# The fourth pair's output experts of the last batch as three f32r passes, with two issue orders moved

## The diff under test

In the last batch pair 3 is multiplied as three f32r products too. ScalarE rounds its eight experts (`o_hi_4`) and its turned heads between masks of pair 2; VectorE subtracts for the lower parts and makes all eight lower z itself, one after each z. In all batches pair 2 is turned after expert 6 instead of after expert 8, and in head 7 each of the four tile groups of `values` from tile 4 on comes before the scores that it followed. In the prologue ScalarE's exponential of the keys comes ahead of the first rounding of the value experts, GpSimd subtracts the last two value experts before the second `deviation` instead of behind it, and TensorE has six more filler products.

```diff
 LAST_ORDER = (
-    ("values", (0, 1, 2, 3)), ("score", (0, 1)), ("values", (4,)), ("score", (2, 3)), ("values", (5,)), ("score", (4, 5)),
-    ("values", (6,)), ("score", (6, 7)), ("values", (7,)),
+    ("values", (0, 1, 2, 3, 4)), ("score", (0, 1)), ("values", (5,)), ("score", (2, 3)), ("values", (6,)),
+    ("score", (4, 5)), ("values", (7,)), ("score", (6, 7)),
 )
...
+        oT_lo_4 = o_sb[:, :, H - 2:H, :].rearrange("p t h k -> p t (h k)")
+        oT_rounded_4 = v_lo[:, :, (H - 2) * K:H * K]
...
+        def lower_slot_4(e):
+
+            places = (tiles(k_l1[:, 1, :]), tiles(q_hl[:, 0, :]), tiles(p_rounded[:, 0, 2 * N:3 * N]),
+                      tiles(p_rounded[:, 1, P_AT[T] - N:P_AT[T]]))
+            return places[e % 4]
+
+        last_pair = slice((HP - 1) * E, HP * E)
+        o_hi_4 = k_l1[:, 0, :].rearrange("k (e d) -> k e d", d=C)
...
             lower_values(range(2, 6))
+            pool.wait_ge(x1_ready, upto(x1_ready, 1))
+            pool.wait_ge(v_hi_ready, 3)
+            lower_values(range(6, 8))
+            pool.wait_ge(v_lo_ready, 16)
             deviation(1)
             pool.wait_ge(rstd_ready, upto(rstd_ready, 2))
             pool.wait_ge(xn_ready, upto(xn_ready, 2 * T))
-            pool.wait_ge(v_hi_ready, 3)
-            lower_values(range(6, 8))
             keep_x1()
...
                 turned_rounded(1)
-                z_masks(range(7, 16))
+                if last:
+                    nc.scalar.activation(o_hi_4, o_w[:, last_pair, :], ACT.Copy).then_inc(o_hi_4_ready, 1)
+                z_masks(range(7, 14))
+                if last:
+                    act.wait_ge(oT_ps, upto(oT_ps, HP))
+                    nc.scalar.activation(oT_rounded_4, tiles(turned(HP - 1)), ACT.Copy).then_inc(oT_hi_4_ready, 1)
+                z_masks(range(14, 16))
...
+            exp_keys(4)
             act.wait_ge(values_loaded, 16)
             upper_values(slice(0, 2))
-            exp_keys(4)
             exp_queries()
...
-                    v.scalar_tensor_tensor((z_hi if p in SPLIT else z)[:, n % Z_SLOTS, :], chosen(p), float(E - e), turned(p),
+                    if last and n == (HP - 1) * E:
+                        dve.wait_ge(oT_hi_4_ready, 1)
+                    v.scalar_tensor_tensor((z_hi if p in SPLIT or last and p == HP - 1 else z)[:, n % Z_SLOTS, :], chosen(p), float(E - e), turned(p),
                                            ALU.is_equal, ALU.mult).then_inc(z_ready, 1)
+                    if last and n == 14:
+                        dve.wait_ge(o_hi_4_ready, 1)
+                        v.tensor_tensor(o_lo[:, last_pair, :], o_w[:, last_pair, :], o_hi_4.bitcast(f32),
+                                        ALU.subtract).then_inc(o_lo_4_ready, 1)
+                    if last and p == HP - 1:
+                        if e == 0:
+                            link(v.tensor_tensor(oT_lo_4, tiles(turned(p)), oT_rounded_4.bitcast(f32), ALU.subtract))
+                        if e == 2:
+                            dve.wait_ge(z_used, upto(z_used, SPLIT[1] * E + 2))
+                        if e >= 4:
+                            dve.wait_ge(z_used, upto(z_used, n - 3))
+                        v.scalar_tensor_tensor(lower_slot_4(e), tiles(chosen(p)), float(E - e), oT_lo_4,
+                                               ALU.is_equal, ALU.mult).then_inc(z_lo_4_ready, 1)
...
+                    elif last_batch and p == HP - 1:
+                        if e == 0:
+                            pe.wait_ge(o_lo_4_ready, 1)
+                        for o in (o_hi_4[:, e, :], o_lo[:, n, :]):
+                            for i in range(2):
+                                mm(bank(i), o, z_hi[:, n % Z_SLOTS, i * 512:(i + 1) * 512], start=False, stop=False)
+                        pe.wait_ge(z_lo_4_ready, e + 1)
+                        for i in range(2):
+                            last = mm(bank(i), o_hi_4[:, e, :], lower_slot_4(e)[:, 4 * i:4 * i + 4, :], start=False,
+                                      stop=n == HP * E - 1)
...
-                    if n in (E, 2 * E):
-                        turn_pair(p + 1)
+                    if n in (E - 2, 2 * E):
+                        turn_pair(2 + n // (2 * E))
...
-            keep_busy(24, 4)
+            keep_busy(30, 4)
```

More of the change, by code:

```diff
@@ L122, in adaln_block @@
         o_lo_ready = sem("o_lo_ready")
+        o_hi_4_ready = sem("o_hi_4_ready")
+        o_lo_4_ready = sem("o_lo_4_ready")
+        oT_hi_4_ready = sem("oT_hi_4_ready")
+        z_lo_4_ready = sem("z_lo_4_ready")
         bk_zeros = sem("bk_zeros")
```

## The program it belongs to

```python
# b = 4 batches, n = 1024 tokens, 128 channels; 8 heads of 64, 8 experts
h = layernorm(x) * (1 + ca) + sa
x = x + ga * linear_attention(h)
h = layernorm(x) * (1 + cb) + sb
q, k = h @ w_q, h @ w_k                       # split into 8 heads
gates = sigmoid(h @ w_gate)                   # b, head, n, expert
gm = one_hot(argmax(gates), 8) * gates        # one expert for each token and head
values = einsum('bhne,ehdk,bnd->bhnk', gm, value_experts, h)
attn = softmax(causal(q * SCALE @ k.T))
out = einsum('bhij,bhjk->bhik', attn, values)
out = einsum('bhne,ehkd,bhnk->bhnd', gm, output_experts, out).sum(heads)
x = x + gb * out
```

## Where the time went without the edit

| | |
|---|---|
| median of 3 runs | 932.57 us |
| the profiled execution: its time, its span | 933.49 us, 931.8 us |
| TensorE busy | 908.6 us (98%) |
| VectorE busy | 711.6 us (76%) |
| ScalarE busy | 525.2 us (56%) |
| GpSimd busy | 381.6 us (41%) |
| chain of waits that ended last | TensorE 86%, VectorE 6%, issue 3%, ScalarE 2% |

### Profiler output for the unedited kernel

How to read it: one execution, slowest core, us unless ns; L and a number is a source line. 1 busy time by engine, 2 the same in 40 slices (tenths; PEclk the granted TensorE clock), 3 DMA queues, 4 the chain that set the end, 5 groups by cost and what they waited for, 6 DMA issues and landing times.

```text
span 931.8 us, 19911 instructions
## 1 busy us (share of the span) xinstructions
PE 908.6 (98%) x8202; PEld 700.3 (75%) x8204; DVE 711.6 (76%) x1482; ACT 525.2 (56%) x640; POOL 381.6 (41%) x417
## 2 busy tenths in 40 slices
PE   7899999999999999999999999999999999999997
PEld 4577788776767788886867878888685777888673
DVE  6789777758969967749877987775996897775782
ACT  4353477469453277747915327765863435775690
POOL 5432344318602244433931234442680123443581
PEclk9999999999999999999999999999999999999999
DMA  9495000020269000010039400002003910001100
GB/s 266 149 35 1 2 2 2 3 91 1 73 64 1 1 2 2 3 55 39 1 114 23 1 1 2 3 2 92 1 1 114 1 2 1 3 2 36 58 1 23
DMA packets 52110, 29.71 MB, mean 32 GB/s; under 512 B 35250, under 2 KB 47923, under 8 KB 50867
## 3 DMA queue, kind: packets, MB, share of 16 engines
q1 hardware_dynamic: 51874, 28.04, 25.2%
q10 hardware_dynamic: 144, 0.39, 0.1%
HBM read 22.99 MB, written 5.31 MB: 30 GB/s over the span
## 4 chain that ended last, share of the span: by engine, by line
PE 86%; DVE 6%; issue 3%; ACT 2%; POOL 1%; DMA 1%; POOLq 0%; DVEq 0%; SPq 0%
PE PS L1298 16%; PE PS L1317 16%; PE PS L1415 12%; PE PS L1265 8%; PE PS L1409 5%; PE PS L1336 5%; PE PS L1338 5%; PE PS L1337 5%; PE PS L1230 4%; DVE v_sb L942 4%; PE PS L1130 3%; PE PS L1412 3%; PE PS L1176 1%; PE PS L1202 1%; PE PS L1150 1%
## 5 line engine op out<-in xcount | busy, mean ns | idle before, releaser
L917 DVE CUSTOM_DVE_ANT_0 PS<-PS,causal_row 128x640 f32<-128x640 f32 (+7 forms) x256 | 192.4, 774 | 79.5 <-PE PS L1265 78.6
L684 ACT ACTIVATE p_sb<-PS 128x768 f32<-128x768 f32 (+7 forms) x256 | 155.7, 649 | 161.2 <-PE PS L1298 159.7
L477 POOL TENSOR_SCALAR_AFFINE_SELECT p_sb<-p_sb 128x128 f32<-128x128 f32 x256 | 91.4, 368 | 209.6 <-ACT p_sb L684 207.7
L942 DVE COPY_PREDICATED v_sb<-p_sb,PS 128x512 f32<-128x512 uint32 x224 | 152.4, 740 | 13.3 <-PE PS L1338 11.5
L1317 PE MATMUL PS<-v_sb,p_sb 128*64 128x65 f32 x4608 | 157.5, 224 | 0.5
L1317 PEld LDWEIGHTS PS<-v_sb,p_sb 128*64 128x64 f32 x4608 | 143.0, 138 | 19.5 <-issue 11.9
L1298 PE MATMUL PS<-q_hl,k_hh 128*128 128x512 f32 (+3 forms) x384 | 118.3, 362 | 5.0 <-issue 2.3
L1415 PE MATMUL PS<-qk,o_w 128*128 128x512 f32 x256 | 113.6, 594 | 0.0
L1298 PE MATMUL PS<-q_hm,k_l 128*128 128x512 f32 (+3 forms) x384 | 108.3, 347 | 0.0
L1265 PE MATMUL PS<-k_hh,q_hl 128*128 128x512 f32 (+3 forms) x384 | 106.1, 361 | 1.2 <-DVE m L917 1.2
L1336 PE MATMUL PS<-v_hi,h_hi 128*128 128x512 f32 x256 | 102.4, 400 | 0.1
(11 more groups left out here) (184 smaller groups left out, 1455.4 us busy)
## 6 DMA issues: line engine op xcount, KB each, us to landing
v_lo<-v_lower SPq DMA_DIRECT2D x3, 2048.0 KB, 7.8
q_hm<-o_upper SPq DMA_DIRECT2D x4, 1024.0 KB, 4.8
x_sb<-x SPq DMA_DIRECT2D x4, 512.0 KB, 6.8
qk<-v_exp SPq DMA_DIRECT2D x1, 2048.0 KB, 9.3
o_w<-o_exp SPq DMA_DIRECT2D x4, 512.0 KB, 13.2
v_lower<-v_lo SPq DMA_DIRECT2D x1, 2048.0 KB, 6.9
q_hl<-sel_rows SPq DMA_DIRECT2D x16, 128.0 KB, 2.9
k_hh<-sel_rows SPq DMA_DIRECT2D x16, 128.0 KB, 2.9
```

Of the source, the lines that this page charges most:

```text
L477: nc.gpsimd.affine_select(diagonal, diagonal, [[1, 128]], ALU.is_ge, 0.0, base=0, channel_multiplier=-1).then_inc(prob_masked, 1)
L684: nc.scalar.activation(p_sb[:, h % 2, P_AT[j]:P_AT[j + 1]], src, ACT.Exp, scale=SCALE).then_inc(prob_ready, 1)
L917: v.tensor_tensor_reduce(keys_of, keys_of, causal_row[:, N - 128 * (t + 1):N], 1.0, -3e38, ALU.add, ALU.max, m8[:, h % 2, t:t + 1]).then_i ...
L942: v.copy_predicated(v_sb[:, t, :, 0:K], pick, tiles(value_slot(n), K)).then_inc(val_picked, 1)
```

## Measured

The kernel needs nearly the same time, 0.44% more.

The changed kernel takes 937.07 us (median of 6 runs, 935.68 to 938.04) against 932.74 us before (median of 6 runs, three of them new); the ratio is 1.0044, 95% interval 1.0033 to 1.0054: some 4.1 us slower. The profiled execution took 936.24 us with a span of 934.5 us, 2.7 us more than the span before.

What follows compares the result with a forecast made beforehand. TensorE was taken to bound the kernel nearly everywhere, GpSimd's lower z and ScalarE's masks in the last batch's pair 2. Sum: 932.6 - 0.6 (tail) + 1.8 (head 7) - 0.7 (prologue) = 933.1 us, range 930.6 to 934.9 us.

Steps and rivals of the forecast that it cites:

- two terms: Last head of each batch, +1.8 us in all; end of the last batch's output experts, -0.6 us.
- the smaller: End of the last batch's output experts, with pair 3 as f32r: counted as -0.6 us.
- Head 7: Last head of each batch: turning waits for the last exponentials, fuller groups give some back; +0.45 us each, +1.8 us in all.
- The strongest way to a faster kernel: Scores' reordering costs TensorE nothing, other two parts give 2.0 us: 930.6 us; chance of over 0.2% faster 0.23.
- The tail: Last batch's output experts: VectorE's subtraction and sixteen spreads take 19.3 us, end 1.0 us sooner; counted as -0.6 us.
- the 0.4 us: Last batch's output experts: allowance for slower spreads beside GpSimd, between 1.0 us sooner and the counted -0.6 us.
- The prologue: Kernel's start: keys' exponential up to 0.7 us sooner, a subtraction without its GpSimd neighbour; counted as -0.7 us.

## Afterwards

### Why the prediction was wrong: two terms were too small, and the smaller had the wrong sign

The main cause of the loss is head 7's new order, in which the last scores of a batch's last head stand directly ahead of the turning (transposing) of the pairs of heads: alone it makes the kernel 3.0 us slower (2.1 to 3.9), where the whole change makes it 4.1 us slower. The rest is the fourth pair, whose lower spreads on VectorE collide with GpSimd: they make the last batch's output experts 1.46 us longer.

- Head 7. The prediction said that the last products of values hide ScalarE's last exponentials and that the new order exposes them: a wait of 0.8 us, of which the fuller groups ahead of it give 0.3 us back, counted as 0.45 us a batch and 1.8 us in all. The wait was right: TensorE stands 0.79 us for ScalarE in every batch. What was wrong was the size, twice. Only 0.12 us was given back: head 7 takes 12.22 us instead of 11.55 us, 0.67 us more. And what follows the probabilities was left out: GpSimd masks the late ones first, its deviation for the next batch's layernorm starts 0.29 us later, and turning takes 7.78 us instead of 7.55 us in three batches. That is 4 x 0.67 + 3 x 0.23 = 3.4 us where no row of maxima (the small transfer that the scores need) is late. With the old order put back into the changed kernel both stages returned to 11.55 and 7.55 us and the loss fell from 4.1 to 2.2 us.
- The strongest way to a faster kernel was said to be that the scores' order costs nothing because the short groups already wait as long for exponentials. They do not: in batches 2 and 3 before, the profile lists no wait of TensorE inside head 7. The order cost nothing only in batch 0, and for another reason: there the row of maxima came late in both traces (3.6 us), the scores waited 1.46 us for it before and 0.85 us after, and head 7 took 13.06 and 13.09 us.
- The tail. The prediction counted one subtraction and sixteen spreads at 1.13 us on VectorE (its row gives 1.15 us), which put the end 1.0 us sooner, and took 0.4 us of that off for running beside GpSimd: 0.6 us less. The last experts took 1.46 us more (56.56 against 55.10 us). The start came as forecast, VectorE beginning 33.0 us after the stage's first product where 33.3 us was counted, and so did the undisturbed spreads (1.13 to 1.14 us from one to the next); the 0.4 us was the term that failed. The rate had been read from spreads out of PSUM, which are not slowed beside GpSimd (1.15 us each). The lower spreads read both operands from SBUF, and the two that met GpSimd took 2.92 and 2.03 us instead of 1.21 us, 2.5 us more. The prediction had such a pair in its own rows: VectorE's subtraction of two SBUF operands in the prologue took 1.38 us beside GpSimd (0.69 us alone, in the trace after). It was counted there and not in the tail. With five upper spreads put ahead, so that none met, the stage took 54.54 us, 2.02 us less than in the changed kernel and 0.56 us less than before; VectorE's part then took 19.5 us where 19.3 us was counted, the last products behind it 1.3 us where 0.7 us was counted.
- The prologue. Forecast 0.7 us sooner; 0.89 us sooner in the two traces, and alone the kernel took 932.27 us, 0.3 us less (-1.1 to 0.6). The sign may be right, the size is under what the runs resolve.
- The range. The sum was 0.5 us above before and the range ended at 934.9 us. The sum that the stages show is 4.5 us above before; missing were 2.1 us in the tail, 1.6 us in head 7 and 0.4 us in the prologue.

### What to carry to other kernels

When two kinds of work alternate on an engine, look at the last of each before a barrier: here the group that ends the stage should have been the one that no other engine has still to work on, and the cost of the swap went on, by another 0.23 us a batch, into what GpSimd did next in order. Before work is moved to VectorE beside GpSimd, read where its operands lie: a duration measured with an operand in PSUM didn't hold here for the same operation with two operands in SBUF (1.15 us against 2.92 and 2.03 us). In this kernel it was enough to do the operations that read PSUM first, while GpSimd was still at work.

### What the runs showed of the hardware

A VectorE operation with two SBUF inputs and a GpSimd operation that reads SBUF took turns. GpSimd's product ran from 908.24 to 910.40 us; the lower spread that VectorE began at 908.56 us ended at 911.48 us, 1.08 us behind it; GpSimd's next product, begun at 910.37 us, ended at 913.48 us, 2.00 us behind the spread; and VectorE's next lower spread ended 1.09 us behind that. Each ended about its own undisturbed length (1.21 and 2.14 us) after the other, so each waited for the whole of the other's operation. VectorE operations with one operand in PSUM ran beside GpSimd at 1.15 us. The page "SBUF — State Buffer" of the Trainium skill says in its section "SBUF: two separate sides" that of such a pair whichever starts first gets the shared ports for the whole instruction and the other blocks fully, and in "Who interferes with whom" that a VectorE instruction with at most one SBUF input, outside the two-port modes, does not contend. The traces agree, with the numbers above.

The small transfer of the row of maxima took 1.8 us in one batch and 3.6 us in another of the same execution, on which 1.46 us of TensorE's time hung. In the eight traces of all kernels 26 of the 32 rows of head 7 took 1.8 to 2.1 us and six took 3.0 to 3.6 us. In each of these six a packet of 16 KB on the instruction queue began 0.9 to 1.2 us after the row was sent. Three of the other 26 rows had such a packet begin before they landed, too, at 1.1 to 1.6 us, and were not late; the other 23 had none. So the late rows go with instruction loads, but no experiment moved one, and the cause is not shown.

With 24 filler products the granted clock of TensorE fell to half (1.2 GHz) for 3.4 us in the prologue of all three traces, behind 2.13 to 2.14 us in which the engine stood still. With 30 filler products it stayed at the full 2.4 GHz there in all five traces, behind 0.99 to 1.00 us of standing still.
